# A conditioned S5 block on one core: first chunk's w1 products in three parts, b2 of chunks 4 to 7 added with the residual on GpSimd, and orders of the first turn revised

**Trace summary.** The page is one execution under the profiler, slowest core; times in us unless marked ns, Lnnn a source line. Parts: engine busy times, 40 slices in busy tenths (PEclk is TensorE's granted clock), DMA queues, the critical chain, the costliest instruction groups (busy, mean ns, idle before and its releaser), DMA issues.

```text
span 102.8 us, 2051 instructions
## 1 busy us (share of the span) xinstructions
PE 97.7 (95%) x662; PEld 84.1 (82%) x662; DVE 76.6 (74%) x300; ACT 54.4 (53%) x121; POOL 66.1 (64%) x119
## 2 busy tenths in 40 slices
PE   5999999999999999999988999999999999999990
PEld 5896689696777989896968897989698988888880
DVE  5299978898999887799697949955984489807072
ACT  0612927892565274845954495469527362373600
POOL 2986496838994999588999897889789234000000
PEclk9999999999999999999999999999999999999999
DMA  1578990000000000200200020002001100020202
GB/s 29 153 226 233 258 357 26 6 0 3 0 0 0 0 13 0 102 0 0 102 0 0 6 102 0 0 23 85 0 0 64 38 0 0 10 102 0 102 26 77
DMA packets 4536, 5.51 MB, mean 54 GB/s; under 512 B 871, under 2 KB 2349, under 8 KB 4526
## 3 DMA queue, kind: packets, MB, share of 16 engines
q1 hardware_dynamic: 4108, 5.18, 15.5%
q10 hardware_dynamic: 290, 0.20, 0.8%
q0 software_dynamic: 128, 0.00, 0.1%
HBM read 3.29 MB, written 2.10 MB: 52 GB/s over the span
## 4 chain that ended last, share of the span: by engine, by line
PE 48%; POOL 24%; DVE 14%; issue 5%; ACT 5%; POOLq 0%; DVEq 0%
PE p_y L1024 16%; POOL rstd L287 8%; PE p_h L989 5%; PE p_t L873 5%; PE p_h L993 4%; PE p_h L990 4%; POOL skip_part L310 4%; ACT n L774 3%; POOL w L355 3%; POOL x_shifted L302 2%; PE p_bc L877 2%; DVE w_part L622 2%; DVE w L646 2%; DVE raw_stats L453 2%; POOL var_eps L281 2%
## 5 line engine op out<-in xcount | busy, mean ns | idle before, releaser
L799 ACT ACTIVATE h<-p_h,b_col 128x512 f32<-128x512 f32 x32 | 21.6, 687 | 24.2 <-PE p_h L993 21.3
L1024 PE MATMUL p_y<-w_sb,h 128*128 128x128 f32 x232 | 30.5, 276 | 0.0
L1024 PEld LDWEIGHTS p_y<-w_sb,h 128*128 128x128 f32 x232 | 28.2, 192 | 0.6 <-ACT h L799 0.3
L287 POOL TENSOR_TENSOR rstd<-var_eps,minus_half 128x4 f32<-128x4 f32 x16 | 16.7, 1045 | 0.3
L774 ACT ACTIVATE n<-x_sb,norm_bias,rstd 128x128 f32<-128x128 f32 x32 | 13.2, 487 | 4.4 <-POOL norm_bias L292 4.4
L989 PE MATMUL p_h<-v_hi,w_lo 128*128 128x512 f32 x28 | 12.3, 441 | 0.0
L993 PE MATMUL p_h<-v_lo,w_hi 128*128 128x512 f32 x28 | 11.1, 398 | 0.2 <-DVE v_lo L655 0.2
L990 PE MATMUL p_h<-v_hi,w_hi 128*128 128x512 f32 x28 | 11.0, 394 | 0.0
L596 DVE TENSOR_TENSOR z<-p_bc,shift_state 128x128 f32<-128x128 f32 x15 | 4.3, 286 | 8.2 <-PE p_bc L925 4.2
L355 POOL TENSOR_TENSOR w<-w_part,shift 128x512 f32<-128x512 f32 x5 | 6.4, 1289 | 4.6 <-DVE w_part L622 4.6
L319 POOL TENSOR_TENSOR skip<-skip_part,x_shifted 128x512 f32<-128x512 f32 x6 | 7.9, 1316 | 2.0 <-DVE w L646 1.3
(11 more groups left out here) (223 smaller groups left out, 203.4 us busy)
## 6 DMA issues: line engine op xcount, KB each, us to landing
x_sb<-in_x_dram SPq DMA_DIRECT2D x8, 256.0 KB, 5.0
out_dram<-y SPq DMA_DIRECT2D x7, 256.0 KB, 2.0
w_sb<-in_L_cond_W_dram SPq DMA_DIRECT2D x2, 256.0 KB, 5.2
wmod<-in_L_cond_Wm_dram SPq DMA_DIRECT2D x1, 256.0 KB, 3.4
out_dram<-y SPq DMA_DIRECT2D x4, 64.0 KB, 1.6
wmod<-in_L_cond_Wm_dram ACTq DMA_DIRECT2D x1, 128.0 KB, 2.5
wmod<-in_L_cond_Wc_dram SPq DMA_DIRECT2D x1, 128.0 KB, 3.6
cond_sb<-in_cond_dram ACTq DMA_DIRECT2D x1, 64.0 KB, 1.9
```

What stands on the lines that cost most here:

```text
L287: pool.tensor_tensor(rstd[k][:, c, :], var_eps[k][:, c, :], minus_half[:, :], ALU.pow) \
L799: nc.scalar.activation(h[:, c % 2, f, :], p_h[f % 2][:, :], ACT.Gelu_apprx_tanh, bias=b1_col[:, f:f + 1]).then_inc(h_ready, 1)
L1024: ins = pe.matmul(ff_bank[:, j * D:(j + 1) * D], h[:, c % 2, f, j * NB:(j + 1) * NB], w2_sb[:, f, :], start=False, stop=ends)
```

**Old kernel.**

| what | value |
|---|---|
| median of 3 runs | 104.92 us (104.81 to 105.0) |
| profiled execution, its own time | 104.53 us |
| span of the profile | 102.8 us |
| PE busy (matmul) | 97.7 us, 95% of the span |
| PEld busy (weight load) | 84.1 us, 82% |
| DVE busy | 76.6 us, 74% |
| ACT busy | 54.4 us, 53% |
| POOL busy | 66.1 us, 64% |
| chain that ended last | PE 48%, POOL 24%, DVE 14%, issue 5%, ACT 5% |
| granted clock of TensorE | 1.0 of full speed over the span |

**Computes.**

```python
mod = t @ Wm + bm
shift_a, scale_a, gate_a, shift_ff, scale_ff, gate_ff = jnp.split(mod, 6, axis=-1)
y_mod = _ln(y) * (1 + scale_a[:, None]) + shift_a[:, None]
a_y = _s5(y_mod, Lam_re, Lam_im, B_re, B_im, C_re, C_im, D_diag, log_step)   # 32 complex states, scanned over the steps
y = y + gate_a[:, None] * a_y
cond = t @ Wc + bc
scale_c, shift_c = jnp.split(cond, 2, axis=-1)
y_norm = _ln(y) * (1 + scale_c[:, None]) + shift_c[:, None]
y_mod = y_norm * (1 + scale_ff[:, None]) + shift_ff[:, None]
h = jax.nn.gelu(y_mod @ W1 + b1)          # W1: 128 x 512
ff_y = h @ W2 + b2                        # W2: 512 x 128
return y + gate_ff[:, None] * ff_y
```

**Patch.** The w1 products of chunk 0 become three fp32r products as those of the other chunks, which needs w1_lo, v_hi and v_lo of chunk 0; in all chunks w1_hi by v_hi now comes first. GpSimd makes w1_lo and the low part of b2 ahead of the skip tables; the low part of b2 was VectorE's before. For chunks 4 to 7 the b2 product on TensorE is gone: GpSimd adds gate_ff times b2 to y1, and VectorE adds that sum at the end. D is loaded to all partitions by a DMA in place of a product with ones and a copy. In turn 0 the rstd of the second norm of chunk 1 comes earlier in GpSimd's order, a wait for `w` of chunk 1 is gone there, and several orders on TensorE, VectorE and ScalarE differ, as well as TensorE's order of turn 2. Lines of context are cut.

```diff
@@ -16,6 +16,7 @@
...
 EARLY = 2
+BIAS_BY_RESIDUAL = 4
 PSUM_COLUMNS = 512
@@ -56,7 +57,7 @@
...
         wmod = sb("wmod", [D, 8 * D])
-        rows = sb("rows", [128, 9 * D])
+        rows = sb("rows", [128, 8 * D])
         ones = sb("ones", [128, 128])
@@ -72,7 +73,7 @@
...
         w2_sb = sb("w2_sb", [D, NF, D])
-        b2_rows = sb("b2_rows", [64, D])
+        b2_rows = sb("b2_rows", [128, D])
         b2_hi = sb("b2_hi", [64, D], F32R)
@@ -137,10 +138,11 @@
...
         w = sb("w", [NB, RING, CW])
-        v_first = sb("v_first", [D, CW])
         v_hi = sb("v_hi", [D, RING, CW], F32R)
...
         h = sb("h", [D, 2, NF, CW])
+        ff_shift = sb("ff_shift", [NB, D])
+        y1_ff = sb("y1_ff", [NB, NC - BIAS_BY_RESIDUAL, CW])
         y2 = sb("y2", [NB, NC, CW])
@@ -204,6 +206,7 @@
...
         w1_done, h_ready, w2_done = sem("w1_done"), sem("h_ready"), sem("w2_done")
+        ff_shift_ready, residual_ready = sem("ff_shift_ready"), sem("residual_ready")
         gated_ff_ready, y2_ready, stored = sem("gated_ff_ready"), sem("y2_ready"), sem("stored")
@@ -242,10 +245,10 @@
...
             load_x(2)
+            sp.dma_start(d_rows[:, :], D_diag.rearrange("(o n) -> o n", o=1).broadcast_to([128, D])).then_inc(d_landed, 16)
             sp.dma_start(w1_sb[:, :], W1).then_inc(w1_landed, 16)
             sp.dma_start(w2_sb[:, :, :], W2.rearrange("(f k) d -> k f d", k=D)).then_inc(w2_landed, 16)
-            for row in (0, 32):
-                sp.dma_start(b2_rows[row:row + 1, :], b2.rearrange("(o n) -> o n", o=1)).then_inc(b2_landed, 16)
+            sp.dma_start(b2_rows[:, :], b2.rearrange("(o n) -> o n", o=1).broadcast_to([128, D])).then_inc(b2_landed, 16)
             for c in range(3, NC):
@@ -343,6 +346,15 @@
...
 
+            def residual_with_bias(c):
+                if c == BIAS_BY_RESIDUAL:
+                    pool.wait_ge(b2_landed, 16)
+                    pool.tensor_tensor(ff_shift[:, :], gate_ff[:, :], b2_rows[:, :], ALU.mult).then_inc(ff_shift_ready, 1)
+                    pool.wait_ge(ff_shift_ready, 1)
+                pool.wait_ge(y1_ready, c + 1)
+                pool.tensor_tensor(steps(y1_ff[:, c - BIAS_BY_RESIDUAL, :]), steps(y1[:, c, :]), over_steps(ff_shift),
+                                   ALU.add).then_inc(residual_ready, 1)
+
             def second_shift():
@@ -360,8 +372,15 @@
...
 
+            def split_b2():
+                pool.wait_ge(b2_hi_ready, 1)
+                pool.wait_ge(w1_split, 1)
+                pool.tensor_tensor(b2_split[32:33, :], b2_rows[32:33, :], b2_hi[32:33, :].bitcast(F32), ALU.subtract) \
+                    .then_inc(b2_split_ready, 1)
+
             def skip_tables():
                 pool.wait_ge(skip_parts_ready, 1)
+                pool.wait_ge(d_landed, 16)
                 pool.tensor_tensor(gate_d[:, :], gate_a[:, :], d_rows[:, :], ALU.mult).then_inc(table_chain, 1)
@@ -370,7 +389,6 @@
...
             pool.wait_ge(rows_zeroed, 1)
-            pool.dma_start(rows[0:1, 8 * D:9 * D], D_diag.rearrange("(o n) -> o n", o=1)).then_inc(d_landed, 16)
             pool.dma_start(rows[0:1, 6 * D:8 * D], bc.rearrange("(o n) -> o n", o=1)).then_inc(bc_landed, 16)
@@ -398,18 +416,19 @@
...
             pool.wait_ge(w_ready, 1)
+            low_w1()
+            split_b2()
+            pool.wait_ge(b2_split_ready, 1)
             skip_tables()
             shift_x(2)
-            low_w1()
             rstd_of(0, 3)
+            rstd_of(1, 1)
             scale_skip(2)
-            rstd_of(1, 1)
-            pool.wait_ge(w_ready, 2)
             add_skip(2)
+            shift_x(3)
             rstd_of(0, 4)
-            shift_x(3)
+            rstd_of(1, 2)
             scale_skip(3)
-            rstd_of(1, 2)
             add_skip(3)
@@ -423,6 +442,10 @@
...
                     rstd_of(0, i + 4)
+                if BIAS_BY_RESIDUAL <= i < NC - 1:
+                    residual_with_bias(i)
+                if i == NC - 2:
+                    residual_with_bias(NC - 1)
 
@@ -562,22 +585,16 @@
...
                .then_inc(turned_ready, 1)
-            dve.scalar_tensor_tensor(c_minus_q_im, num_re, ratio_im, t2, ALU.mult, ALU.subtract).then_inc(q_ready, 1)
-            dve.scalar_tensor_tensor(c_q_re, num_re, ratio_re, t1, ALU.mult, ALU.add).then_inc(q_ready, 1)
-
             def multiply_by_q():
                 by_copy = [R, 2, R]
+                dve.scalar_tensor_tensor(c_minus_q_im, num_re, ratio_im, t2, ALU.mult, ALU.subtract).then_inc(q_ready, 1)
+                dve.scalar_tensor_tensor(c_q_re, num_re, ratio_re, t1, ALU.mult, ALU.add).then_inc(q_ready, 1)
                 dve.wait_ge(q_ready, 2)
...
                                          c_q[0:R, 0:1], other_q[:, :, :], ALU.mult, ALU.add).then_inc(q_table_ready, 1)
-
-            def split_b2():
-                dve.wait_ge(b2_hi_ready, 1)
-                dve.tensor_tensor(b2_split[32:33, :], b2_rows[32:33, :], b2_hi[32:33, :].bitcast(F32), ALU.subtract) \
-                   .then_inc(b2_split_ready, 1)
 
@@ -660,11 +677,16 @@
...
                    .then_inc(gated_ff_ready, 1)
+                residual = y1[:, c, :]
+                if c >= BIAS_BY_RESIDUAL:
+                    dve.wait_ge(residual_ready, c - BIAS_BY_RESIDUAL + 1)
+                    residual = y1_ff[:, c - BIAS_BY_RESIDUAL, :]
                 dve.wait_ge(gated_ff_ready, c + 1)
-                dve.tensor_tensor(y2[:, c, :], ff_bank[:, :], y1[:, c, :], ALU.add).then_inc(y2_ready, 1)
+                dve.tensor_tensor(y2[:, c, :], ff_bank[:, :], residual, ALU.add).then_inc(y2_ready, 1)
 
...
                 c = NC - 1
+                dve.wait_ge(residual_ready, NC - BIAS_BY_RESIDUAL)
                 for k, part in enumerate(LAST_PARTS):
@@ -674,7 +696,7 @@
...
                     dve.wait_ge(gated_ff_ready, NC + k)
-                    dve.tensor_tensor(y2[:, c, at], ff_bank[:, at], y1[:, c, at], ALU.add).then_inc(y2_ready, 1)
+                    dve.tensor_tensor(y2[:, c, at], ff_bank[:, at], y1_ff[:, c - BIAS_BY_RESIDUAL, at], ALU.add).then_inc(y2_ready, 1)
 
@@ -690,9 +712,9 @@
...
             multiply_by_q()
-            raw_stats_of(0, 1, [0, 1])
+            raw_stats_of(0, 1, [0])
             state(0, 0)
-            raw_stats_of(0, 1, [2, 3])
+            raw_stats_of(0, 1, [1, 2, 3])
             state(0, 1)
@@ -707,8 +729,8 @@
...
             state(1, 1)
+            low_v(0)
             scale_input(2)
-            split_b2()
             raw_stats_of(0, 3, [3])
@@ -723,8 +745,8 @@
...
             mean1(4)
+            gate_state(2)
             low_v(1)
-            gate_state(2)
             add_state(2)
@@ -789,8 +811,7 @@
...
                     act.wait_ge(w1_done, NF * (c - RING + 1))
-                into = v_first[:, :] if c == 0 else v_hi[:, c % RING, :]
-                nc.scalar.copy(into, p_t2[:, :]).then_inc(v_hi_ready, 1)
+                nc.scalar.copy(v_hi[:, c % RING, :], p_t2[:, :]).then_inc(v_hi_ready, 1)
 
@@ -837,13 +858,12 @@
...
             nc.scalar.copy(b1_col[:, :], p_y[1][:, 3 * D:3 * D + NF])
-            nc.scalar.copy(d_rows[:, :], p_h[1][:, 2 * D:3 * D])
             nc.scalar.copy(shift1[:, :], p_y[1][:, 0:D])
...
             norm1(2)
-            act.wait_ge(b2_landed, 32)
+            act.wait_ge(b2_landed, 16)
             act.wait_ge(ones_r_ready, 1)
@@ -854,10 +874,11 @@
...
             high_v(1)
-            norm1(4)
             for i in range(1, NC):
...
                 gelu(1, i)
+                if i == 1:
+                    norm1(4)
                 if i + 1 < NC - 1:
@@ -898,8 +919,7 @@
...
                     pe.wait_ge(v_hi_ready, c)
-                if c >= 2:
-                    pe.wait_ge(v_lo_ready, c - 1)
+                    pe.wait_ge(v_lo_ready, c)
                 for j in range(STEPS):
@@ -972,9 +992,7 @@
...
                     if c == 0:
-                        pe.wait_ge(w1_landed, 16)
-                    elif c == 1:
-                        pe.wait_ge(w1_split, 1)
+                        pe.wait_ge(w1_hi_ready, 1)
                 hi, lo = v_hi[:, c % RING, :], v_lo[:, c % RING, :]
@@ -982,22 +1000,15 @@
...
                 tile = slice(f * D, (f + 1) * D)
-                if c == 0:
-                    pe.matmul(p_h[f % 2][:, :], w1_sb[:, tile], v_first[:, :], start=True, stop=True) \
-                      .then_inc(w1_done, 1)
-                    return
-                pe.matmul(p_h[f % 2][:, :], w1_lo[:, tile], hi, start=True, stop=False)
-                pe.matmul(p_h[f % 2][:, :], w1_hi[:, tile], hi, start=False, stop=False)
+                pe.matmul(p_h[f % 2][:, :], w1_hi[:, tile], hi, start=True, stop=False)
+                if c == 0 and f == 0:
+                    pe.wait_ge(w1_split, 1)
+                pe.matmul(p_h[f % 2][:, :], w1_lo[:, tile], hi, start=False, stop=False)
                 if f == 0:
-                    pe.wait_ge(v_lo_ready, c)
+                    pe.wait_ge(v_lo_ready, c + 1)
```

(31 more changed lines are left out.)

**Estimate beforehand.** From about 24 us TensorE's queue was taken as the bound, GpSimd as second limit; 0.68 + 0.30 + 0.61 + 0.46 - 0.35 = 1.7 us saved gave 103.2 us, range 102.3 to 104.2 us.

**Effect.** The kernel now needs 2.4% more time.

The kernel after the change takes 107.57 us (median of 4 runs, 106.99 to 107.99) against 104.96 us before: a ratio of 1.0238, with a 95% interval of 1.0175 to 1.0301. It is slower by 2.6 us, where 1.7 us less had been forecast. The profiled execution took 107.28 us, with a span of 105.5 us.

The account below looks back on a forecast made before the run.

Parts of the forecast that it names:

- The step that failed: GpSimd's order: losing a wait of 1.32 us pays for its new b2 split, helping remove TensorE's 0.61 us wait.
- Three fp32r passes for one fp32 product in chunk 0: TensorE, w1 of chunk 0: passes of 0.23 us replace fp32 products of 0.86 us; four tiles save 0.68 us.
- the wait of 0.30 us for the state: TensorE's wait for z: moving the third w1 tile ahead of the carried state fills it, saving 0.30 us.
- The wait of 0.61 us for w of chunk 3: TensorE's wait should go, saving 0.61 us: GpSimd loses a wait, and TensorE has other work before w in turn 2.
- GpSimd's order up to 54 us: GpSimd as second limit: its rstd, skip and w run back to back, then TensorE waits 0.61 us for chunk 3's w.
- The b2 products of chunks 4 and 5: TensorE: a b2 product takes 0.23 us; removing those of these two chunks saves 0.46 us.
- b2 of chunks 6 and 7: TensorE: removing chunk 6's product saves nothing, chunk 7's next to nothing, since TensorE waits for gelu after it anyway.
- The 0.35 us taken back: Estimated loss of 0.35 us: TensorE waits on v's low part in chunks 0 and 3, whose transposes come later before use.
- The named way to the other side: Turns 3 to 5: GpSimd with residual sums slows VectorE, w 0.7 us late each, about 105.3 us; chance of slower 0.07.

**Why the prediction was wrong.**

A chunk's w is the result of its second norm; TensorE transposes it ahead of the chunk's w1 products. Turn i runs on TensorE from the first w1 product of chunk i to that of chunk i+1, and turn 0 here begins at the transposes of w of chunk 0.

**The main cause.** GpSimd's wait for w of chunk 1, which the change took away, was not idle time to be won: it had kept GpSimd's operations from running beside VectorE's four steps that make this w. Without it, three GpSimd operations of about 1.3 us each, all reading SBUF, ran beside VectorE's four steps, and these took 4.10 us instead of 1.14 us. With that wait alone put back the kernel took 105.26 us instead of 107.57 us, and the steps 1.14 us; with that wait alone taken out of the old kernel it took 105.71 us instead of 104.76 us, and the steps 2.07 us. That wait is about 2.3 us of the 4.4 us between the 103.2 us forecast and the 107.57 us measured; the rest is in the terms below.

**The step that failed** is the one that said that GpSimd loses a wait of 1.32 us, which pays for its b2 split. It counted a wait on an engine as free time and never asked what would run beside what once it was gone. In the new order three full-size operations follow each other there, and the trace of the changed kernel shows what each does to a step of 0.35 us:

```profile
31.79 1.30 DVE L663 SCALAR_TENSOR_TENSOR w<-w_part,rstd,shift 128x128 f32<-128x128 f32 x1 [0.41 <-POOL rstd L290]
...
33.01 0.34 DVE L663 SCALAR_TENSOR_TENSOR w<-w_part,rstd,shift 128x128 f32<-128x128 f32 x1
...
33.27 1.35 DVE L663 SCALAR_TENSOR_TENSOR w<-w_part,rstd,shift 128x128 f32<-128x128 f32 x1
...
34.54 1.35 DVE L663 SCALAR_TENSOR_TENSOR w<-w_part,rstd,shift 128x128 f32<-128x128 f32 x1
```

These are the four steps one by one. Only the second, which began in the gap between two GpSimd operations, takes its 0.34 us; each of the others ends about 0.15 us after a GpSimd operation that had begun before it (these ended at 32.93, 34.47 and 35.74 us). This fits the Trainium skill, SBUF — State Buffer, "Who interferes with whom": a VectorE instruction with two SBUF inputs contends with a GpSimd instruction that reads SBUF, and its second input comes through the shared read interface. The trace agrees: a VectorE sum of the same changed kernel with one operand in PSUM is not slowed by a GpSimd operation running beside it.

```profile
75.36 1.28 POOL L367 TENSOR_TENSOR w<-w_part,shift 128x512 f32<-128x512 f32 x1 [0.69 <-DVE w_part L639]
...
75.93 0.69 DVE L631 TENSOR_TENSOR y<-p_bc,skip 128x512 f32<-128x512 f32 x1
```

**What a late w cost.** From the transposes of w of chunk 0 to the first w1 product of chunk 1 TensorE took 16.18 us in the changed kernel and 12.43 us with the wait back, 3.75 us less. Of that, 2.35 us are the later start of the transposes of w of chunk 1 (12.58 us into the stretch against 10.23 us). The other 1.40 us are a lower clock after TensorE had stood still for 2.28 us, by the windows of the changed kernel (stretch in us, length, busy us with instruction counts, granted clock):

```profile
core 0: us, PE busy (x) PEld busy (x) DVE busy (x) ACT busy (x) POOL busy (x), PEclk, DMA share, GB/s
...
33.60:36.00 2.40, 0.12 (x3) 0.06 (x1) 2.40 (x3) 0.00 (x0) 2.14 (x2) 0.90 0.00 0
36.00:40.00 4.00, 4.00 (x22) 3.96 (x23) 3.91 (x14) 0.59 (x1) 1.66 (x4) 0.64 0.01 2
40.00:45.00 5.00, 5.00 (x43) 4.60 (x41) 2.78 (x12) 4.45 (x10) 4.17 (x6) 1.00 0.02 5
```

In steps of 1 us from 36 to 40 us the granted clock was 0.50, 0.50, 0.54 and 1.00, so until nearly 39 us TensorE ran at 1.2 GHz, the lower of its two levels. The transposes and the 16 w2 products behind them took 0.91 and 2.69 us there (35.94 to 39.54 us), and 0.49 and 1.71 us with the wait back, where the clock stayed at 1.0. The clock is the smaller part of the loss: in one of the four executions of the changed kernel it stayed at 1.00 over the whole span, and that one still took 106.99 us against 105.26 us with the wait back. About 1.6 us of the 3.75 us came back later, as GpSimd's order ran on while TensorE stood still and w of chunk 2 was then waited for no longer: turn 1 took 9.68 us in the changed kernel and 10.77 us with the wait back, turn 2 9.95 against 10.11 us, turn 3 10.15 against 10.50 us.

**The terms of the forecast sum.**

- Three fp32r passes for one fp32 product in chunk 0, 0.68 us, and the wait of 0.30 us for the state, filled by a w1 tile: 0.98 us together, too much. From the transposes of w of chunk 0 to the end of its last w1 product TensorE took 8.56 us before and 7.82 us after, 0.74 us less. The wait is gone, so about 0.44 us are left for the passes. At the end of the second of the four tiles only 0.06 us had been won, as the first tile took 1.07 us against 0.96 us: its third pass had to wait for the low part of v (finished at 25.36 us, the pass began at 25.41 us).
- The wait of 0.61 us for w of chunk 3: gone. With the wait back, turn 2 is 0.82 us shorter than before the change, and turn 0 is 0.54 us shorter. GpSimd's order up to 54 us did not run quite back to back, as had been read: before the change it also waited 1.27 us for the scaling of w of chunk 2, at 42.09 to 43.36 us.
- The b2 products of chunks 4 and 5, 0.46 us: worth nothing. With the wait back, the kernel took 105.26 us without them and 105.20 us with them. TensorE was there sooner but waited for w: in the changed kernel the scaling of w of chunk 5 took 1.79 us beside a skip sum, and TensorE waited 0.39 us for that w. The trace of the kernel before had this in it: w of chunk 5 was finished at 73.98 us and its transposes began at 74.04 us, so a product less ahead of them could win next to nothing. That b2 of chunks 6 and 7 would be worth nothing was right: from turn 6 to the end the kernel took 16.96 us without the products and 16.86 us with them.
- What the sum left out altogether: even with the wait back the kernel is 0.4% slower than before, not 1.7 us faster. The saving of turns 0 and 2 is spent in turns 1 and 3, which are 1.00 and 0.80 us longer than before. By the trace of that run TensorE waits 0.87 us for w of chunk 2 and 0.27 us for w of chunk 4, as GpSimd's skip sums now lie beside the scaling of those w on VectorE (1.49 us instead of 0.69 us for chunk 2, 1.67 us instead of 1.21 us for chunk 4). A part of turn 3's loss is the low part of v, the next term. That was read and not isolated.
- The 0.35 us taken back for waits on the low part of v in chunks 0 and 3: too little, as chunk 3 alone took it. Its first w1 tile takes 1.14 us with the wait back and 0.79 us before the change.

**The named way to the other side** was that GpSimd's 1.3 us operations, with the residual sums added to them, slow VectorE's and so deliver w 0.7 us late in each of turns 3 to 5, for about 105.3 us. It named the right kind at the wrong place: the large loss came in turn 0. It had been given a chance of 7%, where the trace of the kernel before already held a warning. There the scaling of w took 0.69 us alone, and 1.06 to 1.53 us where a skip product or sum ran beside it. And in turn 0 itself, the four steps ahead of those of w of chunk 1, also with two operands in SBUF, took 1.61 us beside the skip product:

```profile
29.07 1.27 POOL L310 TENSOR_TENSOR skip_part<-n,skip_scale 128x512 f32<-128x512 f32 x1
...
29.66 1.61 DVE L634 SCALAR_TENSOR_TENSOR w_part<-y,mean_var,scale 128x128 f32<-128x128 f32 x4
```

In the changed kernel, with that skip product moved back, the same four steps took 1.13 us; the skip product had moved from beside them to beside the four steps that follow.

**What to carry to other kernels.**

Before a semaphore wait on GpSimd is removed or its order changed, list which VectorE instructions with both operands in SBUF would then run beside it; here such steps took 1.30 to 1.35 us in place of 0.34 us, about as long as one GpSimd operation. A wait that looks like idle time can be what keeps a short chain on VectorE short, and only a chain that sets TensorE's start makes it worth keeping: with the wait back, the four steps of w of chunk 7 took 3.00 us beside the residual sums and 1.14 us without these sums, and turn 6 took 7.30 against 7.20 us. Work taken off TensorE counts only in stretches where TensorE, and not the loop through the other engines, ends last.

**What the runs showed of the hardware.**

A train of GpSimd operations holds up a chain of short VectorE steps with both operands in SBUF nearly as long as the train lasts: four steps of 0.35 us, 1.14 us together, took 4.10 us beside three operations of 1.27 to 1.39 us, which held up three of the four, and 2.07 us beside a single one, which held up one. GpSimd itself was slowed little in this stretch (1.27 to 1.39 us). A wait of 2.28 us on TensorE was followed by about 3 us at a granted clock of 0.50 (1.2 GHz, the lower of its two levels; the upper is 2.4 GHz), where the same products ran at 1.00 with the wait back, and that cost 1.40 us more on top of the wait.
